# Attention B of a hybrid block: 2944-column squares, joined roots and arctangents, and a first pair handled tile by tile

## The edit

GpSimd's first eight blocks of squares are 2944 columns each in place of 3072, and two blocks of 4096 and 3072 follow, in place of 4096 and 2048. From the second head on the roots are taken for pairs (0, 1), (2, 3) and (4, 5) in one instruction each, and 6 and 7 by themselves. The arctangents are taken for two pairs in one instruction in all heads. The first pair's values are scaled, multiplied and its places clipped first for tile 0 and then for tile 1. A joined root waits for the block that its last pair needs.

```diff
--- before.py
+++ after.py
@@ -1640,11 +1640,12 @@
             run_of = {i: r for r, tiles in enumerate(runs) for i in tiles}
             run_after = {p: [r for r, tiles in enumerate(runs) if tiles[0] // 2 == p] for p in range(PAIRS)}
             n_runs, n_bank_parts = len(runs), len(bank_parts)
-            beside_clips, pair_cols = 3 * T // 2, 2 * T
+            beside_clips, pair_cols = 23 * P, 2 * T
             early = [(k * beside_clips, (k + 1) * beside_clips) for k in range(PAIRS)]
             by_pool = (NT - 1) * T
             squares = early + [(c, min(c + pair_cols, by_pool)) for c in range(PAIRS * beside_clips, by_pool, pair_cols)]
             squares_of = [next(k + 1 for k, (_, c1) in enumerate(squares) if c1 >= min((p + 1) * pair_cols, by_pool)) for p in range(PAIRS)]
+            root_groups = [(0, 1), (2, 3), (4, 5), (6,), (7,)]
             with ExitStack() as ctx:
                 def sem(name):
                     return ctx.enter_context(nc.semaphore("ab_" + name))
@@ -1674,6 +1675,7 @@
                 logged, part_logged = sem("logged"), sem("part_logged")
                 f_ready = sem("f_ready")
                 scale_steps, scaled, pv_done = sem("scale_steps"), sem("scaled"), sem("pv_done")
+                first_scaled, first_pv_done = sem("first_scaled"), sem("first_pv_done")
                 acc_copied, u_turned, out_steps = sem("acc_copied"), sem("u_turned"), sem("out_steps")
                 out_links, scale_links = 4, 1
@@ -1755,16 +1757,23 @@
                             nc.tensor.matmul(psX[k % 2][:], minus_one[:], neg8[:, i, c:c + BANK], start=False,
                                              stop=True).then_inc(part_ready, 1)
+                        def first_products(head):
+
+                            pe.wait_ge(acc_copied, head)
+
+                            pe.wait_ge(first_scaled, head + 1)
+                            for j in range(OWN_TILES):
+                                last = nc.tensor.matmul(sums[32 * j:32 * j + 32, 0, :], vst[:, 0, :], f[:, 0, j * P:(j + 1) * P],
+                                                        start=True, stop=False, skip_group_check=True)
+                            last.then_inc(first_pv_done, 1)
+
                         def products(head, p):
-                            if p == 0:
-
-                                pe.wait_ge(acc_copied, head)
                             pe.wait_ge(scaled, head * PAIRS + p + 1)
-                            for i in (2 * p, 2 * p + 1):
+                            for i in (2 * p, 2 * p + 1) if p > 0 else (1,):
                                 for j in range(OWN_TILES):
                                     last = nc.tensor.matmul(sums[32 * j:32 * j + 32, 0, :], vst[:, i, :], f[:, i, j * P:(j + 1) * P],
-                                                            start=(i == 0), stop=(i == NT - 1), skip_group_check=True)
+                                                            start=False, stop=(i == NT - 1), skip_group_check=True)
                             last.then_inc(pv_done, 1)
                         for p in range(PAIRS):
@@ -1781,6 +1790,7 @@
                             for k in range(3):
                                 minus_half_angle(h, k)
                             next_cosines(0, [0, 1])
+                            first_products(h)
                             for p in range(PAIRS):
                                 minus_half_angle(h, 3 * p + 3)
                                 products(h, p)
@@ -1796,11 +1806,14 @@
                     @block.vector
                     def _(dve):
-                        def clip_cosines(head, p):
-                            if head > 0:
+                        def clip_cosines(head, p, some=range(per_pair)):
+                            if head > 0 and p == 0 and some[0] == 0:
+
+                                dve.wait_ge(first_pv_done, head)
+                            elif head > 0:
                                 dve.wait_ge(pv_done, (head - 1) * PAIRS + p + 1)
-                            for n in range(p * per_pair, (p + 1) * per_pair):
+                            for n in [p * per_pair + m for m in some]:
                                 dve.wait_ge(c_ready, number(head, "cosines", n) + 1)
                                 for a, b, cosine in pieces(number(head, "cosines", n)):
@@ -1831,17 +1844,31 @@
                             nc.vector.scalar_tensor_tensor(tiles, neg[:, first:last + 1, :], float(np.pi) / 2 / ONE8, tiles,
                                                            ALU.mult, ALU.subtract).then_inc(halved, 1)
+                        def scale_first(head):
+                            link = Linked(dve, scale_steps, head * (PAIRS + 1) * scale_links)
+
+                            dve.wait_ge(f_ready, head * NT + 1)
+
+                            dve.wait_ge(pv_done, head * PAIRS)
+                            nc.vector.reciprocal(vst[:, 0:1, HD], ncol[:, 0:1])
+                            link(nc.vector.reciprocal(rcol[:, 0:1], ncol[:, 0:1]))
+                            nc.vector.tensor_tensor(vst[:, 0, 0:HD], VO[:, head, 0, :],
+                                                    rcol[:, 0:1].broadcast_to([P, HD]), ALU.mult).then_inc(first_scaled, 1)
+
                         def scale_values(head, p):
-                            tiles = slice(2 * p, 2 * p + 2)
-                            link = Linked(dve, scale_steps, (head * PAIRS + p) * scale_links)
+                            tiles = slice(2 * p if p > 0 else 1, 2 * p + 2)
+                            link = Linked(dve, scale_steps, (head * (PAIRS + 1) + p + 1) * scale_links)
                             dve.wait_ge(f_ready, head * NT + 2 * p + 2)
                             dve.wait_ge(pv_done, head * PAIRS + p)
+                            if p == 0:
+
+                                dve.wait_ge(first_pv_done, head + 1)
                             nc.vector.reciprocal(vst[:, tiles, HD], ncol[:, tiles])
                             link(nc.vector.reciprocal(rcol[:, tiles], ncol[:, tiles]))
                             nc.vector.tensor_tensor(vst[:, tiles, 0:HD], VO[:, head, tiles, :],
-                                                    rcol[:, tiles].unsqueeze(2).broadcast_to([P, 2, HD]), ALU.mult).then_inc(scaled, 1)
+                                                    rcol[:, tiles].unsqueeze(2).broadcast_to([P, 2 if p > 0 else 1, HD]), ALU.mult).then_inc(scaled, 1)
                         def copy_sums(head):
@@ -1870,11 +1897,16 @@
                                     normalise(h - 1)
                             for run in range(n_runs):
                                 half_angles(h, run)
-                            for p in range(PAIRS):
+                            scale_first(h)
+                            if more:
+                                clip_cosines(h + 1, 0, range(per_tile))
+                            scale_values(h, 0)
+                            if more:
+                                clip_cosines(h + 1, 0, range(per_tile, per_pair))
+                            for p in range(1, PAIRS):
                                 scale_values(h, p)
                                 if more:
-                                    if p > 0:
-                                        pair_signs(h + 1, p - 1)
+                                    pair_signs(h + 1, p - 1)
                                     clip_cosines(h + 1, p)
                             copy_sums(h)
                             if more:
@@ -1895,19 +1927,25 @@
                     @block.scalar
                     def _(act):
-                        def root_pair(head, p):
-                            pair = flat(2 * p, 2 * p + 1)
-                            rest = pair if head == 0 else f[:, NT - 1, :] if p == PAIRS - 1 else None
+                        def root_pairs(head, pairs):
+                            tiles = flat(2 * pairs[0], 2 * pairs[-1] + 1)
+                            rest = tiles if head == 0 else f[:, NT - 1, :] if pairs[-1] == PAIRS - 1 else None
                             if rest is not None:
-                                act.wait_ge(neg_ready, head * NT + 2 * p + 2)
+                                act.wait_ge(neg_ready, head * NT + 2 * pairs[-1] + 2)
                                 nc.scalar.activation(rest, rest, ACT.Square).then_inc(self_squared, 1)
-                                act.wait_ge(self_squared, p + 1 if head == 0 else PAIRS + head)
+                                act.wait_ge(self_squared, pairs[-1] + 1 if head == 0 else PAIRS + head)
                             if head > 0:
-                                act.wait_ge(squared, (head - 1) * len(squares) + squares_of[p])
-                            nc.scalar.activation(pair, pair, ACT.Abs_reciprocal_sqrt, bias=1.0, scale=-1.0).then_inc(rooted, 1)
+                                act.wait_ge(squared, (head - 1) * len(squares) + squares_of[pairs[-1]])
```

(17 more changed lines are left out.)

## The program it belongs to

```python
q, k = _l2norm(to_heads(q)), _l2norm(to_heads(k))
cos = einsum('bhsd,bhtd->bhst', q, k)
g_dist = arccos(clip(cos, -1 + EPS, 1 - EPS))
attn_score = (1.0 + g_dist) ** (-3.2)
n_r, n_c = sum(attn_score, axis=-1), sum(attn_score, axis=-2)
k_tilde = (n_r ** -1)[..., :, None] * attn_score * (n_c ** -1)[..., None, :]
probs = k_tilde / maximum(sum(k_tilde, axis=-1, keepdims=True), 1e-12)
out = einsum('bhst,bhtd->bhsd', probs, v)
```

## The kernel as it stood

| what | value |
|---|---|
| time, median of 3 runs | 2924.91 us (2924.74 to 2937.46) |
| profiled execution, slowest core | 2941.2 us; the eight cores 2895.1 to 2941.2 us |
| VectorE busy | 2569.6 us (87%) |
| ScalarE busy | 2371.8 us (81%) |
| TensorE busy | 2212.1 us (75%) |
| GpSimd busy | 940.2 us (32%) |
| squares on GpSimd, L1894 | 794.7 us in 150 instructions |
| roots, L1910 | 454.8 us in 128 instructions, 22.6 us idle before them |
| arctangents, L1942 | 450.8 us in 128 instructions, 1.0 us idle before them |

### One profiled run, no edit

The page is one execution under the profiler, slowest core; times in us unless marked ns, Lnnn a source line. Parts: engine busy times, 40 slices in busy tenths (PEclk is TensorE's granted clock), DMA queues, the critical chain, the costliest instruction groups (busy, mean ns, idle before and its releaser), DMA issues. The chain is left out here.

```text
span 2941.2 us, 29503 instructions; the slowest of 8 cores (2895.1 to 2941.2 us)
## 1 busy us (share of the span) xinstructions
PE 2212.1 (75%) x10276; PEld 776.8 (26%) x10276; DVE 2569.6 (87%) x3526; ACT 2371.8 (81%) x2074; POOL 940.2 (32%) x560
## 2 busy tenths in 40 slices
PE   6899998799957878667786686766667676676846
PEld 3222222445412222222222122222222222222213
DVE  5888887456679999999999999999999999999943
ACT  1576776411268999999999999999999999999991
POOL 1122223100110715336253352624427254261500
PEclk8798999788757878778778778888888888788887
DMA  2000000100110000000000000000000000000001
GB/s 85 21 17 16 15 15 10 46 1 22 43 43 11 1 11 1 11 11 0 11 1 11 11 1 11 1 11 11 1 11 1 11 5 7 11 1 0 1 1 42
DMA packets 28592, 39.68 MB, mean 13 GB/s; under 512 B 5965, under 2 KB 23501, under 8 KB 28445
## 3 DMA queue, kind: packets, MB, share of 16 engines
q1 hardware_dynamic: 28301, 37.69, 4.7%
q10 hardware_dynamic: 144, 0.10, 0.0%
HBM read 27.62 MB, written 9.96 MB: 13 GB/s over the span
## 5 line engine op out<-in xcount | busy, mean ns | idle before, releaser
L1894 POOL TENSOR_TENSOR ab_f<-ab_f 128x3072 f32<-128x3072 f32 (+2 forms) x150 | 794.7, 5307 | 1147.4 <-DVE ab_neg L1813 1147.4
L1807 DVE TENSOR_SCALAR ab_f<-ab_psC 128x1024 f32<-128x1024 f32 (+1 forms) x614 | 598.6, 1033 | 36.3 <-PE ab_psC L1725 20.6
L1823 DVE TENSOR_TENSOR ab_f<-ab_psC,ab_f 128x1024 f32<-128x1024 f32 (+1 forms) x615 | 590.7, 1033 | 4.7 <-PE ab_psC L1729 3.0
L1754 PE MATMUL ab_psX<-ab_f,ab_per_right 128*128 128x512 f32 x640 | 371.3, 664 | 292.0 <-ACT ab_f L1924 291.8
L1725 PE MATMUL ab_psC<-ab_qs,ab_ks 97*128 97x512 bf16 (+1 forms) x1024 | 413.3, 443 | 145.1 <-DVE ab_f L1807 101.9
L1725 PE MATMUL ab_psC<-X 97*128 97x512 bf16 (+1 forms) x1024 | 404.6, 434 | 121.1 <-DVE ab_f L1807 93.5
L1933 ACT ACTIVATE ab_f<-ab_f 128x2048 f32<-128x2048 f32 x256 | 491.1, 1919 | 1.0
L1910 ACT ACTIVATE ab_f<-ab_f 128x4096 f32<-128x4096 f32 x128 | 454.8, 3608 | 22.6 <-POOL ab_f L1894 21.7
L1942 ACT ACTIVATE ab_f<-ab_f 128x4096 f32<-128x4096 f32 x128 | 450.8, 3603 | 1.0 <-DVE ab_f L1823 0.8
L1729 PE MATMUL ab_psC<-ab_neg,ab_two 128*128 128x512 fp8e4 x1024 | 424.7, 415 | 0.0
L646 ACT ACTIVATE aa_pt<-aa_ps 128x512 f32<-128x512 f32 (+3 forms) x640 | 301.7, 541 | 126.4 <-PE aa_ps L673 123.9
(11 more groups left out here) (222 smaller groups left out, 2074.8 us busy)
## 6 DMA issues: line engine op xcount, KB each, us to landing
f_ew<-in_expert_w SPq DMA_DIRECT2D x4, 1024.0 KB
parts_b_q<-pb_part SPq DMA_DIRECT2D x24, 128.0 KB
parts_b_k<-pb_part SPq DMA_DIRECT2D x24, 128.0 KB
aa_q<-parts_a_q SPq DMA_DIRECT2D x31, 96.0 KB
aa_k<-parts_a_k SPq DMA_DIRECT2D x31, 96.0 KB
X<-in_x SPq DMA_DIRECT2D x4, 512.0 KB, 6.8
parts_a_q<-pa_part SPq DMA_DIRECT2D x24, 64.0 KB, 1.9
parts_a_k<-pa_part SPq DMA_DIRECT2D x24, 64.0 KB, 1.9
```

Source lines behind the costliest of these rows:

```text
L1754: nc.tensor.matmul(psX[k % 2][:], per_right[:], f[:, i, c:c + BANK], start=True, stop=False)
L1807: last = nc.vector.tensor_scalar(place_of(n)[:, a:b, :], cosine, CLIP, -CLIP, ALU.min, ALU.max)
L1823: last = nc.vector.tensor_tensor(place_of(n)[:, a:b, :], numerator, place_of(n)[:, a:b, :], ALU.mult)
L1894: nc.gpsimd.tensor_tensor(cols, cols, cols, ALU.mult).then_inc(squared, 1)
```

## Forecast, written ahead of the run

ScalarE was taken to set the pace in attention B: pair 6 5.5 us late, less 0.4 us for arctangents and 0.3 us absorbed, net 4.8 us a head, 72 us over 15 heads, giving 2997 us, range 2979 to 3012.

## Timing with the edit

New time over old: 1.0172, so slower.

The changed kernel took 2982.73 us (median of 4 runs, 2980.8 to 2993.09), the kernel before 2931.18 us (median of 4, 2924.74 to 2945.25). The ratio is 1.0172, with a 95% interval of 1.011 to 1.0233: slower by 51.6 us.

A forecast was written before the change was run, and what follows sets the result against it.

The forecast's parts named there:

- the direction: Whole kernel: predicted slower, chance 0.91; within 0.5% 0.04, faster 0.05.
- the wait: ScalarE in attention B: joined root of pairs 4 and 5 could start at 2015.0, released at 2022.1, 7.1 us idle.
- the block boundary: GpSimd's squares: eight blocks of 2944 end at 23552, short of pair 5's 24576, so it needs the next block, 7.04 us.
- The gain of joining: ScalarE's roots and arctangents: joining saves about 0.1 us each, 0.4 us for four arctangents.
- Shorter blocks free VectorE: VectorE's signs beside GpSimd's squares: some 0.2 us back per pair, last signs about 1.1 us earlier.
- the first pair tile by tile brings nothing: VectorE, first pair of a head: no gain, since it already waits 1.15 us for tile 3 after clipping pair 0.
- The sum: Attention B: pair 6 5.5 us late, less savings and small waits, net 4.8 us a head, 72 us over 15 heads.
- other small waits: Attention B, per head: other small waits may absorb 0.3 us of the delay.
- The rival of a fast GpSimd: GpSimd's blocks end much earlier, root (4,5) hardly waits, joining and the old 1.47 us gain: about 2895 us; faster, chance 0.05.

## Looking back

### Why the direction and the wait were right, and the first pair was wrong

**The main cause is the block boundary, and it was predicted.** The prediction said that eight blocks of 2944 end at column 23552, short of the 24576 that pair 5 needs, so that the joined root of pairs 4 and 5 must wait for the block of 4096 behind them. It put that wait at 7.1 us; the changed kernel shows 7.66 us, released 12.24 us after the last signs. What shows the cause: the changed kernel with one block more, of 1024 columns up to 24576, ran ScalarE's loop of 15 heads in 1896.8 us in place of 1961.0 us (before: 1883.2 us), so 64 of the 78 us of loss hang on where a block ends, with the same short blocks, joined instructions and split pair. In the eight of 14 heads of its slowest core in which TensorE's clock rose early, that kernel took 124.6 to 125.0 us a head, where the kernel before takes 124.8 us and the changed kernel 129.7 us: with the boundary mended, nothing is left of the 4.9 us a head. The kernel before with blocks of 2944 alone already lost 53.7 us, by waits of 3.91 us for pair 5 and 1.65 us for pair 6.

**Joined roots make the same wait dearer.** Pair 4 has its squares and waits for pair 5's. With joined roots and arctangents added to the blocks of 2944 the loop grew from 1936.9 to 1957.9 us, 21 us or 1.4 us a head. With blocks of 3072 no cost of joining shows: 1921.1 us with it, 1923.4 us without it, both with the first pair split.

**The gain of joining is small, as said.** The prediction gave about 0.1 us for each instruction saved. The rows it named for that (3.62 us for two tiles, 1.89 us for one) would make it 0.16 us, and they are of two different instructions, a root and a square. Eight arctangents took 28.17 us before and four of double length 27.79 us after, 0.095 us for each one saved. The row of before:

```profile
2033.92 28.17 ACT L1942 ACTIVATE ab_f<-ab_f 128x4096 f32<-128x4096 f32 x8
```

The Trainium skill (ScalarE: Activation LUTs, "What ACT_TABLE_LOAD costs") states that an ACTIVATE with immediate scale and bias takes 186 ns and 0.833 ns per column, and that neighbours overlap by about 93 ns. An estimate from that page is 186 - 93 = 93 ns for each one saved; the trace agrees, with 95 ns.

**Shorter blocks free VectorE, and the last signs come earlier.** The signs beside a block take 2.45 us in place of 2.67 us, and the last ones end 0.85 us earlier against the first root, where 1.1 us was said. The rows show the mechanism: after the change GpSimd's block ends at 1999.74 + 5.09 = 2004.83, 0.29 us into signs that began at 2004.54, and 2.45 - 0.29 = 2.16 us is what they take then. Before, a block of 5.31 us from 1958.49 overlapped signs that began at 1963.28 by 0.52 us, and 2.67 - 0.52 = 2.15 us:

```profile
1958.49 5.31 POOL L1894 TENSOR_TENSOR ab_f<-ab_f 128x3072 f32<-128x3072 f32 x1 [56.21 <-DVE ab_neg L1813]
```

The Trainium skill (SBUF — State Buffer, "SBUF: two separate sides") says that VectorE in a two-port mode and GpSimd take their shared ports as an exclusive lock for a whole instruction, the other one blocking; the trace agrees: signs that meet no block take 2.29 us, and those that do grow by the overlap less 0.13 us in both kernels (0.38 us for 0.52 us, 0.16 us for 0.29 us), so the two differ by just the difference of the overlaps.

**The step that failed: that the first pair tile by tile brings nothing.** It was read from VectorE alone, which waits 1.15 us for tile 3's power in the kernel before; with the split alone that wait is gone, and pair 1's scaling starts 10.55 us behind the first pair's, where it was 7.16 us. Split that way in the kernel before, with nothing else, the loop went from 1883.2 to 1923.4 us, 40 us or 2.7 us a head. The split puts tile 1's scaling behind two units of clips; in TensorE's order the next half-angle part stands behind tile 1's products, so it waits with them and reaches ScalarE late: ScalarE's idle time for these parts rose from 20.9 to 56.4 us. Moving tile 0's products back in TensorE's order didn't help (1931.8 us). TensorE's clock is the larger part of it: TensorE had stood still for about 18 us ahead of this stretch in both kernels; in the split kernel, where it then waited another 1.29 us for the first scaled value, the granted clock was 0.50 over the 6.4 us of these products and parts, the lower of its levels (1.2 GHz), and before it was 1.00 (2.4 GHz) in the 6 us that begin with the part behind the products. The heads of this one execution tell the two apart on its slowest core. Where the clock rose before the part behind tile 1's products (1.13 us for it), a head took 125.6 to 126.0 us, about 0.9 us over the 124.8 us of before; this was so in five of 14. In the other nine it rose later (2.08 us for the part), and a head took 127.3 to 129.1 us. So the split with the clock up costs 0.9 us a head, and the lower clock the rest. No run changed the clock by itself, and why it rises in some heads and not in others stays open.

In the changed kernel this cost is nearly hidden: with the first pair whole and the rest as changed, the loop took 1957.9 us against 1961.0 us. The wait for squares comes ahead of the arctangents and logarithms, so VectorE runs ahead of ScalarE there: it stands still 0.68 us for the first power, where before it came to it late, at the end of its half angles. TensorE goes without a pause from its cosines to tile 0's products, its clock is up for the part behind them (1.13 us), and ScalarE doesn't wait, though tile 1's products still stand 1.61 us for their scaled values. So "brings nothing" came close to right for the change as a whole, by the luck of a larger wait beside it, and was wrong for the step by itself.

**The sum.** Predicted were 4.8 us a head, 72 us in all; a head from the second on grew by 4.9 us (124.80 to 129.69 us), and the loop with its longer first step by 77.8 us. ScalarE's rows account for it: 93.8 us more waiting for squares and 3.7 us more waiting for VectorE before the arctangents, less 8.6 us for psX, less 15 x 0.38 = 5.7 us for arctangents and some 15 x 3 x 0.075 = 3.4 us for roots, together 79.8 us. The wait was some 0.6 us longer than the 7.1 us said: the signs gained 0.85 us and not 1.1 us, the two joined roots ahead of it took 13.95 us and not 14.1 us, and the block came 12.24 us after the signs and not 12.1 us. What the prediction called other small waits, 0.3 us, was the wait for psX, 0.6 us a head.

The predicted time of 2997 us was 14 us above the 2982.7 us measured, though the loop grew by more than said. The sum was added to a time of 2924.91 us, some 25 us above the 2900.1 us of the median core in the profiled execution of before; after the change the slowest core (2981.5 us) is only 4.6 us above the median one (2976.9 us). So the time grew by 51.6 us where the loop grew by 77.8 us; the difference lies outside the loop, and no step of the prediction is about it.

**The rival of a fast GpSimd** (blocks that end so much earlier that the joined root hardly waits, 2895 us) did not come: the wait is 7.66 us, and the last signs are only 0.85 us earlier.

### What to carry to other kernels

When blocks of one engine feed units of another, compare the ends of the blocks with the ends of the units before the sizes: 128 columns less a block moved a dependence by a whole block of 7 us, and a cut of 1024 columns, at 0.14 us of extra work for GpSimd (17.47 us against 17.33 us behind the last signs), took most of it back. Joining instructions joins their dependences too: it saves 0.1 us each here, and cost 1.4 us a head where the last part of the join came late. A part of a change should be judged with the larger wait both present and removed: the split pair cost 3 us beside the 7.66 us wait and some 40 us without it, most of that by a lower granted clock of TensorE.

### What the runs showed of the hardware that was not expected

- A wait of 2.88 us of TensorE, soon after one of 0.82 us, was followed by a pair of f32 products at 2.07 us, where the same pair took 1.13 us in the kernel before, after a wait of 0.89 us: the granted clock had fallen to its lower level.
- One program can settle into heads of different length. With the split pair alone, heads of one execution took 125.6 to 126.0 us or 127.3 to 129.1 us, by whether TensorE's granted clock in a stretch of 6.4 us was 0.67 to 0.73 or 0.50 to 0.58.
- GpSimd's squares go at 5.31 us for 3072 columns, 5.09 us for 2944 and 7.01 us for 4096, and none of the blocks that end inside VectorE's signs is longer than the others: the one that pays for an overlap is VectorE (its signs took 2.29 us without one, 2.45 us with 0.29 us of it and 2.67 us with 0.52 us).
